# Final gathers and their transposes cut from 128 to 125 rows in a graph layer on one core

### What is the reference?

```python
neighbors = x[dst]
neighbors_repr = relu(neighbors @ fc_w + fc_b)
aggregated = segment_max(neighbors_repr, src, num_segments=6250)
aggregated = maximum(aggregated, 0.0)
y = concatenate([x, aggregated], axis=1) @ weights_matrix
out = layernorm(x + y, axis=-1)
```

### Which lines change?

The fifty gathers write partitions 0 to 124 and read 125 indices instead of 128. The two transposes of each gathered tile read 125 rows and write 125 columns. Nothing else differs.

```diff
@@ POOL, the fifty gathers
-                pool.indirect_dma_start(agg[t // HG % 2][:, t % HG, :], None, table,
-                                        bass.IndirectOffsetOnAxis(ap=node_at[:, t:t + 1], axis=0)).then_inc(s_agg[t % (2 * HG)], 16)
+                pool.indirect_dma_start(agg[t // HG % 2][0:NP, t % HG, :], None, table,
+                                        bass.IndirectOffsetOnAxis(ap=node_at[0:NP, t:t + 1], axis=0)).then_inc(s_agg[t % (2 * HG)], 16)
@@ TensorE, turn
-                    ins = pe.transpose(xt_ps[:, slot, c * P:(c + 1) * P], agg[s][:, j, c * P:(c + 1) * P], ident)
+                    ins = pe.transpose(xt_ps[:, slot, c * P:c * P + NP], agg[s][0:NP, j, c * P:(c + 1) * P], ident[0:NP, 0:NP])
```

### What does the profiler show before the change?

How to read it: one execution, slowest core, us unless ns; L and a number is a source line. 1 busy time by engine, 2 the same in 40 slices (tenths; PEclk the granted TensorE clock), 3 DMA queues, 4 the chain that set the end, 5 groups by cost and what they waited for, 6 DMA issues and landing times. The chain is left out here.

```text
span 1442.4 us, 10213 instructions
## 1 busy us (share of the span) xinstructions
PE 436.4 (30%) x1903; PEld 269.3 (19%) x1903; DVE 798.8 (55%) x1639; ACT 156.2 (11%) x450; POOL 885.6 (61%) x841
## 2 busy tenths in 40 slices
PE   4998756521111212121211112121211111120296
PEld 2554433310010101010100101010101001010175
DVE  6913999855454545545454545455454545455465
ACT  1222222100000000000000000000000000000056
POOL 0000000177777777777777777777777777777574
PEclk9999555555555555555555555555555555555599
DMA  3222110256566565656565665656565655655556
GB/s 89 71 71 72 36 36 18 75 180 206 186 200 200 195 205 188 203 191 205 184 203 183 206 199 189 208 194 200 194 204 183 204 196 190 202 191 195 169 159 190
DMA packets 79707, 240.50 MB, mean 167 GB/s; under 512 B 17822, under 2 KB 24971, under 8 KB 79691
## 3 DMA queue, kind: packets, MB, share of 16 engines
q0 software_dynamic: 39984, 109.24, 26.4%
q1 hardware_dynamic: 39706, 131.09, 25.2%
HBM read 124.30 MB, written 115.95 MB: 167 GB/s over the span
## 5 line engine op out<-in xcount | busy, mean ns | idle before, releaser
L364 POOL DMA_INDIRECT ring<-h_rows,nbr_now x782 | 835.1, 1068 | 500.0 <-ACT nbr_now L606 262.1
L893 DVE SCALAR_TENSOR_TENSOR runmax<-runmax,same_now,ring 128x256 f32<-128x256 f32 x782 | 381.0, 487 | 523.0 <-DMA ring<-h_rows,nbr_now 501.6
L512 PE MATMUL tp<-hot_i,hot_p 128*128 128x50 bf16 x782 | 40.9, 218 | 820.0 <-DVE hot_i L870 820.0
L512 PEld LDWEIGHTS tp<-hot_i,hot_p 128*128 128x128 bf16 x782 | 34.8, 119 | 852.2 <-DVE hot_i L870 852.2
L868 DVE TENSOR_TENSOR hot_p<-iota,node_p 128x2176 bf16<-128x2176 bf16 x46 | 111.4, 2422 | 4.9 <-issue 4.3
L492 PE MATMUL mm_ps<-w_cat,xt 128*125 128x256 f32 x200 | 103.5, 671 | 23.0 <-ACT xt L417 23.0
L697 DVE TENSOR_TENSOR ring<-ring 128x256 f32<-128x256 f32 (+5 forms) x238 | 105.1, 442 | 3.5
L698 DVE TENSOR_TENSOR ring<-ring 128x256 f32<-128x256 f32 (+5 forms) x238 | 104.5, 439 | 0.0
L406 PE MATMUL mm_ps<-w_cat,xt 128*125 128x256 f32 x200 | 93.9, 620 | 0.6
L417 ACT COPY xt<-xt_ps 128x250 f32<-128x250 f32 x150 | 55.3, 369 | 349.6 <-PE xt_ps L388 300.3
L606 ACT COPY nbr_now<-nbr 128x17 int32 (+1 forms) x46 | 9.4, 207 | 643.2 <-DVE runmax L893 643.2
(11 more groups left out here) (109 smaller groups left out, 364.0 us busy)
## 6 DMA issues: line engine op xcount, KB each, us to landing
running_max<-runmax SPq DMA_DIRECT2D x92, 640.0 KB
running_max<-runmax SPq DMA_DIRECT2D x46, 512.0 KB
running_max<-runmax SPq DMA_DIRECT2D x46, 384.0 KB, 3.1
ring<-h_rows,nbr_now POOLq DMA_INDIRECT x782, 2.9
x_again<-in_x SPq DMA_DIRECT2D x50, 125.0 KB
runmax<-in_x SPq DMA_DIRECT2D x10, 560.0 KB
h_rows<-runmax SPq DMA_DIRECT2D x10, 560.0 KB
out_y<-base SPq DMA_DIRECT2D x10, 560.0 KB
```

Source lines behind the costliest of these rows:

```text
L364: pool.indirect_dma_start(ring[:, h * HR + r, :], None, h_dram, bass.IndirectOffsetOnAxis(ap=nbr_now[:, h, r:r + 1], axis=0)).then_inc(s_r ...
L512: ins = pe.matmul(cnt_ps, hot_p[:, h, r, :], hot_i[:, h, r, :], start=False, stop=False, skip_group_check=True)
L893: dve.scalar_tensor_tensor(out=runmax[:, slot, :], in0=runmax[:, slot - 1 if slot else 2 * HR - 1, :], scalar=same_now[:, h, r:r + 1], in1 ...
```

### How long did it take before?

| | before |
|---|---|
| median of 3 runs | 1447.07 us (1446.24 to 1447.42) |
| span of the profiled execution | 1442.4 us |
| POOL busy | 885.6 us (61%) |
| VectorE busy | 798.8 us (55%) |
| TensorE busy | 436.4 us (30%) |
| ScalarE busy | 156.2 us (11%) |
| queue q0 (gathers issued by POOL) | 39984 packets, 109.24 MB, 26.4% of 16 engines' span |
| queue q1 (transfers issued by SyncE) | 39706 packets, 131.09 MB, 25.2% |

### Faster or slower?

Change in run time: +0.97%.

The changed kernel takes 1458.55 us (1455.58 to 1462.16, 4 runs) against 1446.65 us (1444.84 to 1447.42, 4 runs) for the kernel before: a ratio of 1.0097, 95% interval 1.0071 to 1.0122, so slower by 10 to 18 us. The profiled executions have spans of 1455.9 and 1442.4 us, 13.5 us apart.

The account below looks back on a forecast made before the run. The prediction took POOL's pace of issuing the fifty gathers to bound the last 78 us. It summed 1.0 us (first landing), 2.0 (last landing) and 2.0 (POOL's work) to 5 us, so 1452 us, range 1446 to 1474.

Parts of the forecast that it names:

- POOL's pace bounds the last stage, 1.25 us a gather: In the last 78 us, the pace at which POOL issues the fifty gathers binds the kernel; they start 1.25 us apart.
- 125 rows are spread over five engines as the loads of x are, not over sixteen: Gathers of 125 rows use five DMA engines, 1.43 us for 25 rows each, against 0.46 us for 8 rows on sixteen.
- Each landing grows by about 1.0 us, 1.0 at the start and 2.0 at the end: Gather landings grow: 1.0 us at the first, about 2.0 us at the last beside the output stores; ten buffers hide the rest.
- POOL's work may grow by 40 ns a gather, 2 us in all: On POOL, issuing the fifty gathers may take longer with uneven shares: 2 us added, 40 ns a gather.
- At worst all gathers fall on the same five engines, 1474 us: Slow case for the fifty gathers: 72 us on the same five engines plus the stores' share replace 61 us, near 1474 us.
- The narrower transposes are not on the path: The transposes of 125 rows save a few ns each and are not on the path.

### Why the direction was right and the size too small

The cause. A gather of 125 rows costs POOL 1197 ns, one of 128 rows 947 ns, and POOL's pace sets the length of the last stage, since fifty gathers follow one another on it and TensorE waits for them. From the first gather's start to the last, the 49 distances grew by 12.1 us. That is 12.1 of the 13.5 us between the two profiled spans (1442.4 and 1455.9 us), for timed medians of 1446.65 and 1458.55 us. None of the distances was stretched by a wait: all lie between 1.24 and 1.27 us before, and between 1.48 and 1.51 after. Another 1.3 us is the last gather, which lands 6.08 us after its start in place of 4.79, with 0.25 us of that again POOL's.

Why a smaller gather costs more. One kernel was run for each of five row counts, all else as in the changed kernel (the row for 128 is the kernel before). The stage is the time from the start of the first of the fifty gathers to the end. The packets, by the rows of a gather:

| rows | engines with rows x rows | packets a gather | for each of sixteen | POOL, median ns | stage, us |
|---|---|---|---|---|---|
| 112 | 16 x 7 | 48 | 3 | 924 | 76.2 |
| 128 | 16 x 8 | 48 | 3 | 947 | 77.5 |
| 126 | 14 x 9 | 64 | 4 | 982 | 79.2 |
| 125 | 5 x 25 | 128 | 8 | 1197 | 90.9 |
| 127 | 1 x 127 | 528 | 33 | 2538 | 162.9 |

POOL's time grows with the share of one engine. From 126 to 125 rows it rises by 54 ns for each packet more per engine ((1197 - 982) / 4), and from 125 to 127 by 54 ns again ((2538 - 1197) / 25). From 128 to 126, one packet more, it rises by only 35 ns, and 112 and 128 rows need the same packets and differ by 23 ns. Counted by the rows of the longest share the two large steps are as even, 13 ns a row (215 ns for 16 rows, 1341 ns for 102), so these runs don't tell whether POOL pays by the packet or by the row of a share. It does not pay by the number of engines without rows: eleven of them went with 0.25 us more than for 128 rows, fifteen with 1.59 us. The number of engines that get rows is the largest divisor of the row count up to sixteen: for 125 and 126 the single rows left over show it, five and fourteen packets between 512 B and 2 KB a gather. For 127 there are 31 packets of four rows and one of three, 528 packets in all and a median landing of 10.3 us, which fits one engine. The Trainium skill states the rule for k, the number of engines, as the largest k up to 16 that divides the sizes of the slowest dimension on both sides (DMA: Bandwidth & Descriptors, "Why a DMA increments its semaphore by 16 and not by 1"); these traces agree with it for gathers.

Point by point:

- "POOL's pace bounds the last stage, 1.25 us a gather." Right, and tested: with the transposes at 125 rows, gathers of 128 rows and two clearings ahead of each, the starts came 1.406 us apart, the time from first to last start grew by 7.6 us and the stage by 9.0 us, at unchanged landings. The kernel took 1452.96 us against 1445.76. The 1.4 us beyond the pace came after the last start, where TensorE's granted clock was 0.54 for 3.4 us and two groups of products took 1.71 and 1.65 us in place of 0.86 and 0.88.
- "125 rows are spread over five engines as the loads of x are, not over sixteen." Right: 250 packets of one row in fifty gathers. With gathers of 112 rows, which sixteen engines share evenly, the kernel was as fast as before (ratio 1.0001, 0.9985 to 1.0018) although that gather too leaves partitions out (and with them 13 of the 125 rows that the result needs).
- "Each landing grows by about 1.0 us, 1.0 at the start and 2.0 at the end." Half right. The median from issue to landing went from 3.1 us (2.8 with the transposes alone changed) to 4.2 us, POOL's 0.25 us included. At the end it cost 1.3 us, not 2.0. At the start it cost nothing: the first transposes began at 1369.08 us in place of 1367.72, but in the chain after POOL's gathers follow one another from 1364.98 us on, and the late first landing delays no gather. The row of 2.70 us that was read as the first gather's landing began at the second gather's start. Ten buffers hid the rest, as forecast: POOL waited for a buffer five times, at most 0.3 us, which is no more than its usual gap.
- "POOL's work may grow by 40 ns a gather, 2 us in all." This is the step that failed. It grew by 250 ns, 12.1 us over the stage, six times as much. The forecast put a small price on uneven shares. The price follows the share of one engine, which goes from 8 rows in two packets to 25 rows in seven, and the small packets bring all sixteen engines to the same count, from three to eight each. No row of the kernel before had two gathers with different shares, so the price couldn't be read from it (its 833 gathers all had 48 packets); what could be read was that a price per gather is multiplied by fifty on the path, while a landing counts once. The sum said 1452 us, the kernel took 1458.55. Three of the forecast's 5 us were landings, which brought 1.3 us, and two were POOL's work, which brought 12.1. So that the time rose was foreseen mostly for a lesser reason, and that it stayed inside the range of 1446 to 1474 us is in part luck: the upper end came from a case that doesn't happen, as the next point says.
- "At worst all gathers fall on the same five engines, 1474 us." This doesn't happen. In the changed kernel's stage more than five packets with rows are under way at once for 21 us, so gathers use different engines. With gathers of 127 rows, whose packets with rows take 6.1 us on one engine, the gathers started 2.85 us apart and landed in a median of 10.3 us. The 1474 us also held a share for the stores that was worked out from no row: 1447 us and the 11 us between 72 and 61 make 1458, so 16 us were put on it. That 1458 is near the measured time is chance, since the DMA engines set no pace here.
- "The narrower transposes are not on the path." Right: with the transposes alone at 125 rows the kernel took 1443.85 us against 1442.71 (ratio 1.0007, 0.9991 to 1.0022).

What stays open: whether POOL's time goes by packets (54 ns for one more on each engine) or by rows of a share (13 ns each), as neither fits the small steps of 23 and 35 ns, and whether it is spent on the longest share or on the small packets that fill up the other engines (77 in a gather of 125 rows, 480 in one of 127, both without the one small packet that each of the sixteen engines has anyway). These counts rise together in every run here, so they weren't told apart.

### What carries over to other kernels?

Choose the number of rows of a gather by its divisors, not by how few rows are needed: a gather of 128 rows took POOL 947 ns, one of 125, 126 or 127 took 1197, 982 and 2538, so fetching three rows that nobody reads was cheaper than leaving them out. Where one engine issues gathers back to back and others wait for them, look first at what one issue takes on that engine, since it is paid for each gather, and only then at the landing, which is paid at the ends. A change that is to slow or speed up such a pace has to be measured as the distance from start to start: a small instruction can vanish in the gap.

### What did the runs show of the hardware?

- By the counts of the packets, a gather by POOL gives every one of the sixteen engines the same number of packets, also those without rows: of the 128 packets of a 125-row gather 35 hold rows, 66 have 16 B and 27 have 4 B. With 127 rows 32 hold rows and 496 are small.
- POOL's time for a gather of 1 KB rows follows the share of one engine and not the rows in all: 924 ns for 112 rows and 947 for 128 (two packets with rows for an engine), 982 for 126 (three), 1197 for 125 (seven), 2538 for 127 (32).
- Of the 0.30 us between two gathers on POOL, about half can hold other work: one clearing of 0.17 us lengthened the distance of two starts by 0.03 us, from 1.25 to 1.28.
